# The skip term D*x added on TensorE, its sum copied by ScalarE; silu of z moved to step 17; feature-major outputs as 128 plus 64 rows

**Profiler page.** How to read it: one execution, slowest core, us unless ns; L and a number is a source line. 1 busy time by engine, 2 the same in 40 slices (tenths; PEclk the granted TensorE clock), 3 DMA queues, 4 the chain that set the end, 5 groups by cost and what they waited for, 6 DMA issues and landing times. The chain is left out here.

```text
span 3238.4 us, 48883 instructions
## 1 busy us (share of the span) xinstructions
PE 2764.7 (85%) x13980; PEld 1704.5 (53%) x13981; DVE 1875.0 (58%) x3023; ACT 1561.1 (48%) x3501; POOL 1765.3 (55%) x1031
## 2 busy tenths in 40 slices
PE   4779999966889889889889888986666599999998
PEld 4557777742233323333323333332255599999998
DVE  2322233315999999999999999999577411111111
ACT  1202322224776776776776776776333223323332
POOL 5401111105777888887878887888367533333333
PEclk8759999987889899889889889888855699999999
DMA  4310000003333223333223333322042577777775
GB/s 120 96 36 13 15 15 15 10 15 107 116 101 113 95 91 111 111 111 111 95 88 105 111 111 111 104 96 89 16 144 97 140 164 160 162 164 162 161 164 114
DMA packets 169127, 320.36 MB, mean 99 GB/s; under 512 B 27716, under 2 KB 108189, under 8 KB 168774
## 3 DMA queue, kind: packets, MB, share of 16 engines
q1 hardware_dynamic: 140230, 286.95, 29.7%
q0 software_dynamic: 28800, 32.40, 5.9%
HBM read 247.28 MB, written 59.49 MB: 95 GB/s over the span
## 5 line engine op out<-in xcount | busy, mean ns | idle before, releaser
L1957 DVE TENSOR_TENSOR_SCAN ps<-ps,arena 128x1024 f32<-128x1024 f32 x384 | 878.2, 2287 | 100.1 <-ACT ps L1499 82.2
L803 POOL TENSOR_TENSOR arena<-arena 128x1024 f32<-128x1024 f32 x336 | 786.0, 2358 | 63.0 <-DMA arena<-u_scratch 29.9
L1499 ACT ACTIVATE ps<-arena,nega 128x255 f32<-128x255 f32 x1536 | 634.4, 458 | 2.8 <-DMA arena<-dt_scratch 2.8
L1965 DVE TENSOR_TENSOR arena<-ps,arena 128x1024 f32<-128x1024 f32 x384 | 469.3, 1222 | 11.2
L739 POOL DMA_INDIRECT out_dram<-arena x136 | 212.0, 1559 | 465.3 <-DVE arena L2002 329.3
L976 PE MATMUL ps<-arena 96*128 96x128 f32 x3264 | 388.4, 276 | 0.0
L976 PEld LDWEIGHTS ps<-arena 96*128 96x128 f32 x3264 | 384.2, 193 | 0.0
L1294 PE MATMUL ps<-arena,fold 128*32 128x256 f32 x3072 | 269.1, 438 | 125.5 <-DVE arena L1965 123.5
L1234 PE MATMUL ps<-arena,wconv 128*96 128x512 f32 (+1 forms) x704 | 369.1, 657 | 1.9 <-ACT arena L1598 1.9
L2002 DVE TENSOR_SCALAR arena<-ps,arena 128x192 f32<-128x192 f32 x136 | 56.8, 418 | 513.7 <-PE ps L992 513.7
L1441 ACT ACTIVATE arena<-ps 128x768 f32<-128x768 f32 x136 | 110.2, 810 | 454.0 <-PE ps L976 454.0
(11 more groups left out here) (262 smaller groups left out, 3956.6 us busy)
## 6 DMA issues: line engine op xcount, KB each, us to landing
arena<-w_dram SPq DMA_DIRECT2D x136, 576.0 KB, 4.9
arena<-dt_scratch SPq DMA_DIRECT2D x96, 512.0 KB, 3.9
arena<-u_scratch SPq DMA_DIRECT2D x96, 512.0 KB, 5.1
arena<-bc_scratch SPq DMA_DIRECT2D x120, 256.0 KB, 3.8
arena<-slots_scratch SPq DMA_DIRECT2D x136, 97.0 KB, 3.5
dt_scratch<-arena SPq DMA_DIRECT2D x96, 128.0 KB
u_scratch<-arena SPq DMA_DIRECT2D x96, 128.0 KB
out_dram<-H SPq DMA_DIRECT2D x16, 384.0 KB, 2.6
```

What stands on the lines that cost most here:

```text
L803: nc.gpsimd.tensor_tensor(quarters(hb[k % HRING]), quarters(ub[q % 2]), state_row(Bb[j][m], k), ALU.mult)\
L1499: last = nc.scalar.activation(quarter(buf, s)[:, 1:SEQ], quarter(dtb[q % 2], s)[:, 1:SEQ], ACT.Exp, scale=nega[:, c:c + 1])
L1957: V.tensor_tensor_scan(out=da, data0=da, data1=buf, initial=0.0, op0=ALU.mult, op1=ALU.add).then_inc(scan.sem, 1)
L1965: V.tensor_tensor(quarters(hb[k % HRING]), quarters(decay_buf(k)), state_row(Cb[j][k % GROUPS], k), ALU.mult).then_inc(hc.sem, 1)
```

**Starting point.**

| what | before |
|---|---|
| time, median of 3 runs | 3243.87 us (3239.39 to 3247.99) |
| the profiled execution: its own time, and its span | 3240.44 us, 3238.4 us |
| busy: TensorE, VectorE, ScalarE, GpSimd | 85%, 58%, 48%, 55% of the span |
| scan, L1957, 384 times | 878.2 us, 100.1 us idle before it, 82.2 of them up to ScalarE's exponentials |
| product with C, L1965, 384 times | 469.3 us |
| exponentials, L1499, 1,536 of them | 634.4 us |

**Computes.**

```python
def _mamba(x, ...):                                   # D_INNER = 384, D_STATE = 16
    xm, z = split(x @ m_in_w)
    xm = silu(causal_conv4(xm) + m_conv_b)
    dt, Bm, Cm = split(xm @ m_xproj_w)
    dt = softplus(dt @ m_dt_w + m_dt_b)
    h[t] = exp(dt * A) * h[t - 1] + dt * Bm * xm      # for each of 384 x 16 states
    y = einsum('lbdn,bln->bld', hs, Cm)
    y = y + m_D * xm                                  # the skip term
    y = y * silu(z)
    return y @ m_out_w

xn = layernorm(x)
x_gcn = xn @ gcn_w + gcn_b + conv7(xn) + conv_b
x_mamba = _mamba(xn, ...)
gate = sigmoid(x_gcn @ gate_gcn_w + gate_gcn_b + x_mamba @ gate_mamba_w + gate_mamba_b)
fused = gate * x_gcn + (1.0 - gate) * x_mamba
out = layernorm(fused @ out_w + out_b + residual)
```

**Patch.**

- The skip term: three diagonal matrices (128x128) of D are made once. At steps 0, 8 and 16 TensorE begins the sum in bank 4 with diagonal times x, and the state sums add to it. ScalarE copies the finished bank to SBUF (`y_act`, 128x512) at steps 8, 16 and 0 of the next block, ahead of the exponentials of that step; `y_dve` is gone.
- The silu of z goes from ScalarE's step 11 to its step 17, with a load of the exp and ln table behind it.
- The gcn, Mamba and gate outputs lie as rows 0 to 127 (128 partitions, 512 tokens) and rows 128 to 191 (the two sequences on 64 partitions each, 256 columns). The instructions of ScalarE and GpSimd on them have 512, 256 or 768 columns in place of 512 or 1,024, on 128 partitions in place of 96. TensorE makes the low rows by pairs of matmuls of 64 output rows and 256 columns. The bias of the output comes by a matmul of one row in place of a 97th row. The weights and biases are loaded to match, by 55 transfers in place of 44 ahead of the mixer.

```diff
-        wgg = sb("wgg", [KP, KT, D])
-        wgm = sb("wgm", [KP, KT, D])
-        wout = sb("wout", [KP + 1, KT, D])
+        wgg = sb("wgg", [P, KT, D])
+        wgm = sb("wgm", [P, KT, D])
+        wout = sb("wout", [P, KT, D])
...
-        xg = carve(KP, KT, BT)
-        xmb = carve(KP + 1, KT, BT)
+        dsk = [carve(P, P) for _ in range(DT3)]
+        xg = carve(P, BT + SEQ)
+        xmb = carve(P, BT + SEQ)
...
-        gate = xnC.rearrange("p t f -> p (t f)")[0:KP, :].rearrange("p (k t) -> p k t", k=KT)
+        gate = xnC.rearrange("p t f -> p (t f)")[:, 0:BT + SEQ]
+        part = lambda m: (slice(0, BT), slice(BT, BT + SEQ))[m]
...
-            nc.gpsimd.tensor_tensor(xg, xg, xmb[0:KP], ALU.subtract).then_inc(diff.sem, 1)
+            nc.gpsimd.tensor_tensor(xg, xg, xmb, ALU.subtract).then_inc(diff.sem, 1)
...
-                last = nc.tensor.matmul(ps[0:KP, 7, :], wconv[0:rows, r, m * KP:(m + 1) * KP],
-                                        xnT[j][0:rows, k, :, tap:tap + SEQ], start=(r == 0), stop=(r == CPROD - 1))
+                flags = dict(start=(r == 0), stop=(r == CPROD - 1))
+                if m == 0:
+                    last = nc.tensor.matmul(ps[:, 7, :], wconv[0:rows, r, 0:P], xnT[j][0:rows, k, :, tap:tap + SEQ],
+                                            **flags)
...
+                else:
+                    for h in range(SPB):
+                        last = nc.tensor.matmul(ps[LOW * h:LOW * (h + 1), 7, 0:SEQ], wconv[0:rows, r, P:D],
+                                                xnT[j][0:rows, k, h, tap:tap + SEQ], **flags)
...
-                last = nc.tensor.matmul(ps[0:KP, 7, :], wmo[:, k, m * KP:(m + 1) * KP], xm[j][:, k, :],
-                                        start=(k == 0), stop=(k == DT3 - 1))
+                flags = dict(start=(k == 0), stop=(k == DT3 - 1))
+                if m == 0:
+                    last = nc.tensor.matmul(ps[:, 7, :], wmo[:, k, 0:P], xm[j][:, k, :], **flags)
...
-            ops = [(w, x[0:KP], k) for w, x in ((wgg, xg), (wgm, xmb)) for k in range(KT)]
-            for n, (w, x, k) in enumerate(ops):
-                last = nc.tensor.matmul(ps[0:KP, 7, :], w[:, k, m * KP:(m + 1) * KP], x[:, k, :],
-                                        start=(n == 0), stop=(n == 3))
+            half = lambda h: slice(LOW * h, LOW * (h + 1))
+            cols = lambda h: slice(h * SEQ, (h + 1) * SEQ)
+            ops = ((wgg, xg), (wgm, xmb))
+            if m == 0:
+
+                for h, (w, x) in enumerate(ops):
+                    if h == 1:
+                        last.then_inc(gt_rows.sem, 1)
+                        pe.wait_ge(gt_rows.sem, gt_rows.at(i))
+                    nc.tensor.matmul(ps[:, 7, :], w[:, 0, 0:P], x[:, part(0)], start=(h == 0), stop=False)
+                    for n, (w, x) in enumerate(ops):
+                        last = nc.tensor.matmul(ps[:, 7, cols(h)], w[half(h), 1, 0:P], x[half(h), part(1)],
+                                                start=False, stop=(h == 1 and n == 1))
+            else:
+                for n, (w, x) in enumerate(ops):
+                    for h in range(SPB):
+                        nc.tensor.matmul(ps[half(h), 7, 0:SEQ], w[:, 0, P:D], x[:, cols(h)], start=(n == 0), stop=False)
+                    for h in range(SPB):
+                        last = nc.tensor.matmul(ps[half(h), 7, 0:SEQ], w[half(h), 1, P:D], x[half(h), part(1)],
+                                                start=False, stop=(n == 1))
             last.then_inc(gt_ready.sem, 1)
...
-                for k in range(KT):
-                    last = nc.tensor.matmul(tile_in(5, t), xmb[0:KP + k, k, t * P:(t + 1) * P], wout[0:KP + k, k, :],
-                                            start=(k == 0), stop=(k == KT - 1))
+                h, at = t // 2, BT + t % 2 * P
+                rows = slice(LOW * h, LOW * (h + 1))
+                nc.tensor.matmul(tile_in(5, t), ones[:, :], b1row[:, :], start=True, stop=False)
+                nc.tensor.matmul(tile_in(5, t), xmb[:, t * P:(t + 1) * P], wout[:, 0, :], start=False, stop=False)
+                last = nc.tensor.matmul(tile_in(5, t), xmb[rows, at:at + P], wout[rows, 1, :], start=False, stop=True)
             last.then_inc(out_ready.sem, 1)
...
+        def skip_sum(pe, i, j, f):
+
+            pe.wait_ge(xm_silu.sem, xm_silu.at(i))
+            if f == 0:
+                pe.wait_ge(ysk.sem, ysk.at(i - 1))
+            else:
+                pe.wait_ge(ysk.sem, ysk.at(i, f))
+            nc.tensor.matmul(ps[:, 4, :], dsk[f], xm[j][:, f, :], start=True, stop=False, skip_group_check=True)
 
         def state_sum(pe, i, k):
 
             q, m = divmod(k, GROUPS)
             product_done(pe, i, k)
-            if k == 0:
-                pe.wait_ge(ysk.sem, ysk.at(i - 1))
-            elif k % 8 == 0:
-                pe.wait_ge(ysk.sem, ysk.at(i, k // 8))
             t0 = q % SPB * SEQ
             for s in range(4):
                 last = nc.tensor.matmul(ps[32 * s:32 * s + 32, 4, t0:t0 + SEQ], fold[:, :], quarter(hb[k % HRING], s),
-                                        start=(m == 0), stop=(m == GROUPS - 1))
+                                        start=False, stop=(m == GROUPS - 1), skip_group_check=True)
             last.then_inc(nsum.sem, 1)
...
+                if k % (2 * GROUPS) == 0:
+                    skip_sum(pe, i, j, k // (2 * GROUPS))
                 if not last_of_tile:
                     state_sum(pe, i, k)
...
+        def y_act(act, i, j, f):
+            act.wait_ge(nsum.sem, nsum.at(i, 8 * (f + 1)))
+            nc.scalar.activation(xm[j][:, f, :], ps[:, 4, :], ACT.Copy).then_inc(ysk.sem, 1)
...
-            nc.scalar.activation(xg[:, m, :], ps[0:KP, 7, :], ACT.Identity, bias=xgb[:, m:m + 1])\
+            nc.scalar.activation(xg[:, part(m)], ps[:, 7, part(0) if m == 0 else slice(0, SEQ)], ACT.Identity,
+                                 bias=xgb[:, m:m + 1])\
...
+                if k in (8, 16):
+                    y_act(act, i, j, k // 8 - 1)
+                if back and k == 0:
+                    y_act(act, i - 1, 1 - j, 2)
...
                 if k == 11:
                     if front:
                         xm_silu_act(act, i + 1, 1 - j)
-                    z_silu_act(act, i)
                     if back:
                         tanh_act(act, i - 1)
                     exp_ln_table(act)
                     if front:
                         low_act(act, i + 1)
+                if k == 17:
+                    z_silu_act(act, i)
+                    exp_ln_table(act)
                 if back and k == 12:
...
-        def y_dve(dve, i, j, f):
-
-            dve.wait_ge(nsum.sem, nsum.at(i, 8 * (f + 1)))
-            V.scalar_tensor_tensor(out=xm[j][:, f, :], in0=xm[j][:, f, :], scalar=dskip[:, f:f + 1],
-                                   in1=ps[:, 4, :], op0=ALU.mult, op1=ALU.add).then_inc(ysk.sem, 1)
...
-                if k in (8, 16):
-                    y_dve(dve, i, j, k // 8 - 1)
-                if back and k == 0:
-                    y_dve(dve, i - 1, 1 - j, 2)
...
+            for f in range(DT3):
+                V.tensor_scalar(dsk[f], ident[:, :], dskip[:, f:f + 1], None, ALU.mult)
```

More of the change, by code:

```diff
@@ L171, in build @@
         n1w, n1b = vc[:, 38:40], vc[:, 40:42]
-        gcb, cvb = vc[0:KP, 4:6], vc[0:KP, 6:8]
-        ggb, gmb = vc[0:KP, 8:10], vc[0:KP, 10:12]
+        gcb, cvb = vc[:, 4:6], vc[:, 6:8]
+        ggb, gmb = vc[:, 8:10], vc[:, 10:12]
         cw = vc[:, 12:24].rearrange("p (a b) -> p a b", b=CTAPS)
         cb, dskip = vc[:, 24:27], vc[:, 30:33]
-        xgb, gateb = vc[0:KP, 34:36], vc[0:KP, 36:38]
+        xgb, gateb = vc[:, 34:36], vc[:, 36:38]
         nega = sb("nega", [P, 2 * QS * GROUPS])
@@ L392, in build @@
         mo_kept = event("mamba_out_kept", KT)
+        gt_rows = event("gate_low_rows_summed")
         gt_ready = event("gate_ready", KT)
@@ L623, in _ @@
             sp.dma_start(vc[:, 38:42], d["norm1"]).then_inc(s_wc, 16)
-            for dst, name in ((wconv, "wconv"), (wxp, "wxp"), (wmo, "wmo"), (wgg, "wgg"), (wgm, "wgm")):
+            for dst, name in ((wconv, "wconv"), (wxp, "wxp"), (wmo, "wmo")):
                 sp.dma_start(dst[:, :, :], d[name]).then_inc(s_wc, 16)
-            sp.dma_start(wout[0:KP, :, :], d["wout"]).then_inc(s_wc, 16)
-            sp.dma_start(wout[KP:KP + 1, 1, :], d["outb"].rearrange("(o f) -> o f", o=1)).then_inc(s_wc, 16)
+            for dst, name in ((wgg, "wgg"), (wgm, "wgm"), (wout, "wout")):
+                sp.dma_start(dst[0:KP, 0, :], d[name][:, 0, :]).then_inc(s_wc, 16)
+                sp.dma_start(dst[KP:P, 0, :], d[name][0:P - KP, 1, :]).then_inc(s_wc, 16)
+                for h in range(2):
+                    sp.dma_start(dst[LOW * h:LOW * (h + 1), 1, :], d[name][P - KP:KP, 1, :]).then_inc(s_wc, 16)
             sp.dma_start(wdt[0:RANK, :], d["wdt"]).then_inc(s_wc, 16)
@@ L633, in _ @@
```

(51 more changed lines are left out.)

**Estimate beforehand.** VectorE was taken to set the pace, with ScalarE's bursts counting too. Per block 0.65 + 0.3 + 1.7 - 0.6, about 2.0 us, made 32 us gained in 16 blocks: 3212 us, range 3192 to 3238.

**Outcome.** Slower: a run takes 2.6% more time than it did.

The kernel became slower: 3325.08 us (3323.47 to 3325.78) where it took 3241.91 us, ratio 1.0258 with a 95% interval of 1.0243 to 1.0272. The forecast was 3212 us, 3192 to 3238. The profiled execution took 3324.76 us, its span is 3322.5 us (3238.4 before).

A forecast was written before the change was run, and what follows sets the result against it.

The forecast's parts named there:

- The step that failed first: TensorE, layer 1 mixer: three more matmuls a block, the 64-row halves should run side by side; counted as nothing.
- The second step that failed: Skip term, per block: VectorE's additions gain 0.65 us at step 0, 0.3 at step 16; ScalarE's copy loses 0.6.
- the addition: VectorE's skip addition at step 0: losing it should be a full gain, 0.65 us after overlap.
- the silu of z: ScalarE's burst at step 11, which delays step 14's scan: losing this silu gains 1.48 us of the 1.7 us counted.
- The quarter of the tanh: ScalarE's burst at step 11: a quarter of the tanh's columns goes, about 0.25 us of the 1.7 us gained.
- VectorE sets the pace: Token mixer of layer 1: VectorE's own work and ScalarE's bursts count; idle before scans 5.6 us a block.
- The silu with its two table loads: ScalarE, step 17: a burst of 4.0 us, nearly no new wait, since VectorE has output additions and statistics there.
- The copy on ScalarE at step 8: Copy of the sum, some 0.58 us, just ahead of step 10's exponentials, whose scan waits already: 0.6 us lost.
- the addition's removal: VectorE's skip addition at step 8, before a scan that waits for ScalarE soon after: gain estimated at 0.
- At step 16 the removal: VectorE's skip addition at step 16, before a scan that waits for ScalarE soon after: gain estimated at 0.3 us.
- the other side: Step 17's burst and the copies each open 1.5 us waits before scans: 40 us more, 3252 us; chance of slower 0.08.

**Why the prediction was wrong.**

The main cause of the measured outcome is the output projection on TensorE. It makes twelve matmuls a block whose rows go 1, 128, 64, 1, 128, 64, ..., where it made eight of 96 and 97 rows. They took 7.7 us in place of 2.7 in most blocks, and VectorE, which sets the pace, waited 6.1 us for them where it had waited next to nothing. With the same twelve matmuls sorted by rows, and nothing else changed, the kernel took 3261.92 us in place of 3325.08: 63.2 of the 83.2 us lost. The sorted stretch takes 3.85 us. The other large cause is the skip term's three diagonal matmuls, 40.3 us where they were tried on the old rows.

**The step that failed first** was the one on TensorE: "TensorE gets three more matmuls a block, but the halves of 64 rows should run side by side; I count nothing for it." The halves did run side by side where they stand next to each other: in the convolution product two of them start 0.01 us apart. But the projection has four matmuls more, its halves stand alone between others, and there are eleven changes of row count inside it.

- Each change costs time. Alternating matmuls start 0.52 us apart; sorted ones of 1 or 128 rows 0.37 us apart (the change ahead of the group included), sorted ones of 64 rows 0.21 us, and those of before, alternating 96 and 97 rows, 0.34 us. The Trainium skill, page "TensorEngine Tiling (Array Packing)", section "Key Properties", says that changing the tiling mode, and not just the tile, drains TensorE. The trace agrees: between two matmuls of different modes the weight loads show a gap of 0.23 us, which the sixteen loads of before do not have. At the same clock the alternating twelve took 6.24 us and the sorted twelve 3.85.
- The clock made it worse. In the alternating stretch of twelve the granted clock fell from 1.00 to 0.50 with TensorE's matmuls filling every window shown, and the matmuls went from 0.52 to 0.93 us apart. That is 1.4 of the 7.7 us: in three blocks it fell only at the end of the stretch, which then took 6.24 us. VectorE waited 2.7 to 3.3 us there, partly because the projection also began 1.4 to 1.6 us earlier. The clock stayed at 1.00 in the sorted stretch (3.85 us) and in one with eight alternating matmuls (4.17 us). Why it falls is open.
- The change of the rows alone cost 52.0 us (3293.64 us). Outside the projection it cost nothing: sorted, the whole change took 3261.92 us, and the skip term and the silu on the old rows 3270.56 us.

**The second step that failed** was that the skip term is a gain. It and the silu alone, on the old rows, took 3270.56 us, 28.9 us over before, where the sum had a gain of about 30. Here too the failed term is the nothing counted for TensorE. The diagonal matmuls stand on TensorE just ahead of what others wait for: at step 0 one takes 2.0 us at the clock of 0.50 ahead of the transposes, and the scan of step 5 waits 1.7 us; at step 16 one takes 0.95 us ahead of the output projection, and VectorE waits 1.1 us. Without the diagonal matmuls the same kernel took 3230.26 us, 40.3 us less. That is 3.3 us below the kernel with only the silu moved (3233.56 us). So what VectorE and ScalarE gain together by the skip term is 3.3 us, where 0.35 us a block was counted, 5.6 us.

**Terms that were mis-sized** are the addition, which cost VectorE 0.52 us and not 0.65, and the silu of z, 1.5 us of the 1.7 us counted at step 14. Moved alone it took the wait from 3.99 to 3.37 us and the kernel to 3233.56 us, 8.3 us less than before. Behind the silu stood a wait for TensorE's x projection, which the silu had covered and which then showed as 0.77 us. The quarter of the tanh that was to bring another 0.25 us took the wait to 3.79 us with the new rows alone; in the whole change, beside the moved silu, it brought nothing (3.37 to 3.38 us).

What held: VectorE sets the pace and its waits are the account. Their differences and the additions gone give 84.7 us of a span that grew by 84.1. The silu with its two table loads opened no wait behind step 17, as said, except in the first block. The copy on ScalarE at step 8 with the addition's removal lengthened the wait of step 10 from 0.67 to 1.87 us with the old rows; this is about the 0.58 us of the copy and the 0.52 us of the addition, which was counted as no gain. At step 16 the removal brought 0.2 us where 0.3 was said: of its 0.52 us the scan of step 17 waits 0.31.

The prediction named as the other side ScalarE's burst and copies, 3252 us. The time ended on that side by another way. Its account went by VectorE and ScalarE and gave TensorE no line, because VectorE had waited almost never for it.

By the differences, the whole change in one block of steady state is: +6.1 us for the projection (of which about 1.0 is the diagonal matmul ahead of it), +1.5 us of longer waits for ScalarE (7.0 in place of 5.5), -1.6 us of additions, 6.0 us. Such a block lasts 102.4 us in place of 96.5. Eleven blocks are like this, 66 us; three in which the clock fell late lost 3.2 to 3.6 us each, and the end of the mixer the rest.

**What to carry to other kernels.**

An engine that the pacing engine almost never waits for can have very little room: ahead of the output additions TensorE's last matmul ended 0.2 to 1.7 us early before the change, and most blocks have 0.36 us there even where VectorE waits. A change that lengthens one stretch by 5 us uses that up at once. So lay out what is ahead of each hand-over, in order, with its new length, for every engine that the change touches. Keep matmuls of one row mode together, here worth 63.2 us; a layout with 128 plus 64 rows alternates modes wherever sums are made tile by tile. Before a burst is shortened, look at what waits behind it for another engine.

**What was unexpected of the hardware.**

- The granted clock fell from 1.00 to 0.50 within an uninterrupted run of matmuls. In the block shown, TensorE's matmuls fill the windows from 1237 to 1245 us, and the clock is 1.00 up to 1241 us and 0.50 from 1243 us on. The profile models the ends of matmuls, so a full window does not show that TensorE worked all the time. In both kernels with twelve alternating matmuls the clock fell in all fifteen blocks, in three of them only as the stretch ended. Which part of them does it is left open.
- A change between 96 and 97 rows costs nothing that shows (0.34 us a matmul), one between 128 and 64 rows about 0.18 us (0.52 against 0.34 us).
- Matmuls of 64 rows and 192 columns in a row start 0.21 us apart on average, those of 128 rows 0.37 us, with the same columns. The trace has the 64-row ones starting in pairs, 0.01 us apart.
